# Router sums partly on TensorE, paced W1 gathers, and reordered loads in a transformer block with a routed FFN

**Profile.** One profiled execution on the slowest core, in us unless ns is written; L12 is line 12 of the kernel. 1 busy time (PEld: TensorE's weight loads), 2 busy tenths in 40 slices (PEclk: granted clock), 3 DMA queues, 4 the chain that ended last, 5 costly groups with the idle time before them and its releaser, 6 DMA issues.

```text
span 2857.8 us, 57645 instructions; the slowest of 8 cores (2847.2 to 2857.8 us)
## 1 busy us (share of the span) xinstructions
PE 2740.8 (96%) x18322; PEld 1527.4 (53%) x18322; DVE 1539.8 (54%) x3097; ACT 1217.6 (43%) x2117; POOL 554.8 (19%) x307
## 2 busy tenths in 40 slices
PE   4999999999999999968999999999889999999999
PEld 2666666667777777633444444444334444444444
DVE  6666666556666666664655455555533333333333
ACT  2777777776777777633444444444300000000000
POOL 2111111003444444441000000000121111111111
PEclk9999999999999999989999999999989999999999
DMA  9655555466767677687262444255744544444443
GB/s 206 181 148 147 144 146 144 97 145 186 212 218 210 212 226 222 179 186 160 89 147 85 116 118 119 89 130 129 173 178 174 176 173 171 170 171 172 173 171 126
DMA packets 349503, 458.63 MB, mean 160 GB/s; under 512 B 210320, under 2 KB 282272, under 8 KB 336928
## 3 DMA queue, kind: packets, MB, share of 16 engines
q1 hardware_dynamic: 327552, 395.41, 46.9%
q0 software_dynamic: 12448, 25.97, 6.1%
q10 hardware_dynamic: 9216, 33.56, 2.9%
HBM read 249.64 MB, written 180.36 MB: 150 GB/s over the span
## 4 chain that ended last, share of the span: by engine, by line
PE 92%; DMA 3%; DVE 2%; issue 1%; ACT 1%; POOL 1%; SPq 0%; DVEq 0%; ACTq 0%; POOLq 0%
PE pc L1286 22%; PE pc L1222 13%; PE pc L1325 12%; PE pc L1333 11%; PE pc L1240 7%; PE pc L1214 6%; PE pf L1139 4%; PE pf L1095 4%; PE pa L1333 4%; PE pa L1286 4%; PE pa L1159 2%; PE pa L1115 2%; DMA hscr<-arena 2%; DMA arena<-x 1%; ACT arena L517 1%
## 5 line engine op out<-in xcount | busy, mean ns | idle before, releaser
L517 ACT ACTIVATE arena<-pf 128x512 bf16<-128x512 f32 x1024 | 602.7, 597 | 264.3 <-PE pf L1139 147.7
L1286 PE MATMUL pc<-arena 128*128 128x512 bf16 x3072 | 688.4, 380 | 21.5 <-DVE arena L956 18.9
L1286 PEld LDWEIGHTS pc<-arena 128*128 128x128 bf16 x3072 | 300.9, 98 | 388.3 <-issue 30.3
L1222 PE MATMUL pc<-arena 128*128 128x256 bf16 x3584 | 464.2, 273 | 32.8 <-DMA arena<-arena 30.3
L1222 PEld LDWEIGHTS pc<-arena 128*128 128x128 bf16 x3584 | 349.8, 98 | 98.0 <-issue 34.5
L1047 DVE SCALAR_TENSOR_TENSOR arena<-pc,arena 128x512 f32<-128x512 f32 x192 | 132.8, 692 | 432.8 <-PE pc L1325 268.1
L1325 PE MATMUL pc<-arena 128*128 128x512 bf16 x1536 | 344.3, 381 | 15.3 <-DVE arena L1000 14.3
L1333 PE MATMUL pc<-arena 128*128 128x512 bf16 x1536 | 342.4, 379 | 3.0 <-DMA arena<-w,idxw 2.5
L962 DVE SCALAR_TENSOR_TENSOR arena<-pc,arena 128x512 bf16<-128x512 f32 x256 | 176.9, 691 | 282.2 <-ACT arena L602 162.2
L1480 POOL TENSOR_TENSOR arena<-arena,ctxT 128x1024 f32<-128x1024 f32 x64 | 150.2, 2367 | 611.5 <-DMA arena<-x1scr 611.5
L1240 PE MATMUL pc<-arena 128*128 128x512 bf16 x1024 | 265.6, 379 | 0.8 <-DMA arena<-arena 0.4
(11 more groups left out here) (101 smaller groups left out, 2837.1 us busy)
## 6 DMA issues: line engine op xcount, KB each, us to landing
arena<-x SPq DMA_DIRECT2D x64, 1024.0 KB, 6.3
hscr<-arena SPq DMA_DIRECT2D x128, 512.0 KB, 3.1
arena<-hscr SPq DMA_DIRECT2D x64, 1024.0 KB, 5.4
x1scr<-arena SPq DMA_DIRECT2D x32, 1024.0 KB, 4.5
arena<-x1scr SPq DMA_DIRECT2D x32, 1024.0 KB, 9.5
out<-arena ACTq DMA_DIRECT2D x64, 512.0 KB, 4.6
xqscr<-arena SPq DMA_DIRECT2D x16, 1792.0 KB, 7.4
arena<-xqscr SPq DMA_DIRECT2D x16, 1792.0 KB, 10.5
```

Source lines behind the costliest of these rows:

```text
L517: act.activation(qk[f % 4][:, h * 512:h * 512 + 512], PF[:, h * 512:h * 512 + 512], AF.Exp).then_inc(s_exp, 1)
L1222: i_m = pe.matmul(bank[:, jj * 256:(jj + 1) * 256], wt[:, dc, c:c + 128], xt[:, dc, :], start=(first and dc == 0 and jj == 0), stop=(dc == ...
L1286: i_m = pe.matmul(bank, wt[:, dc, :], mv[:, dc, :], start=(first and dc == 0), stop=(dc == 3), skip_group_check=True)
```

**Old kernel.**

| what | value |
|---|---|
| time, median of 3 runs | 2860.71 us (2857.14 to 2861.9) |
| the profiled execution's own time | 2859.34 us |
| its span on the slowest core | 2857.8 us (cores: 2847.2 to 2857.8) |
| mean granted TensorE clock | 0.989 to 0.990 of full speed on all cores |
| TensorE busy | 2740.8 us, 96% |
| VectorE, ScalarE, GpSimd busy | 54%, 43%, 19% |
| DMA | 458.63 MB, mean 160 GB/s |

**Task.**

```python
def layer(x):                       # x: (8, 8192, 1024)
    y = layernorm(x)
    q, k, v = y @ Wq + bq, y @ Wk + bk, y @ Wv + bv       # 16 heads of 64
    qp, kp = exp(q @ wq_feat), exp(k @ wk_feat)           # 256 features
    D_inv = 1 / (einsum('bnhf,bhf->bnh', qp, kp.sum(1)) + 1e-6)
    context = einsum('bnhf,bnhd->bhfd', kp, v)
    out = einsum('bnhf,bhfd,bnh->bnhd', qp, context, D_inv)
    x = x + out @ Wproj + bproj
    y = layernorm(x)
    top1 = argmax(y.mean(axis=1) @ Wr + br, axis=-1)      # one expert per sequence
    h = relu(y @ W1[top1] + b1[top1])                     # 1024 -> 4096
    return x + h @ W2[top1] + b2[top1]                    # 4096 -> 1024
```

**Modification.**

- The last 256 tokens' part of the router's sum is no longer added by GpSimd: TensorE sums it from the normalized bf16 tokens with a column of ones, into the same PSUM columns as the sum of the rest.
- The router's first index is that of half rows: the first W1 block comes in two halves. W1's layout in DRAM is by quadrants, and the first two groups of a unit wait for the gathered block only, the combined ones later.
- From the fourth block on a W1 gather also waits for the units of the first product; the order of the first 32 units interleaves two token blocks for 11 instead of 8 W1 blocks.
- W2's last block has a place of its own and is gathered ahead of the others. W2 and hidden-value combining for the first unit of the second product move ahead of it; its residual is loaded earlier, in two parts. Hidden values have four store buffers instead of three.
- At the beginning Wv's quarters load in the order in which they are multiplied, the first of them earlier; the statistics of pieces 4 and 5 move from unit 1 to unit 2, and 6 and 7 to unit 3.

```diff
-    arena = sb("arena", [128, 99392], BF16)
+    arena = sb("arena", [128, 102400], BF16)
...
+    w2blk = wblk[0:15] + [bvw(196608, 128, 2048)]
+
+    w1q = [{n: w[:, 512 * i:512 * i + 512].rearrange("p (dc f) -> p dc f", f=128)
+            for i, n in enumerate(("11", "12", "21", "22"))} for w in wblk]
...
-    hst = [bvw(184320 + 4096 * i, 128, 2048) for i in range(3)]
+    hst = [bvw(o, 128, 2048) for o in (184320, 188416, 192512, 200704)]
...
-    U1 = [(k, j) for j in range(8) for k in (0, 1)]
-    U1 += [(k, j) for k in (0, 1) for j in range(8, 16)]
+    U1 = [(k, j) for j in range(11) for k in (0, 1)]
+    U1 += [(k, j) for k in (0, 1) for j in range(11, 16)]
...
         def ldx1(g):
             if g >= 3:
                 sp.wait_ge(s_ost[g % 3], 32 * (g // 3))
+            elif g == 0:
+
+                sp.wait_ge(s_h11, NU1)
+                sp.wait_ge(s_h12, NU1 - 1)
+                sp.wait_ge(s_h22, NU1 - 1)
+                sp.dma_start(out=o_t[0][:, 0:D], in_=x1_scr[0:128, :]).then_inc(s_ldx1[0], 16)
+                sp.dma_start(out=o_t[0][:, D:2 * D], in_=x1_scr[128:256, :]
+                             ).then_inc(s_ldx1t, 16)
+                return
...
+            if u == NU1 - 1:
+                ldx1(0)
             sp.wait_ge(s_relu, min(3 * (u + 1) + 1, 3 * NU1))
...
-        ldx1(0)
         ldh0(1)
...
-        def wcombine(W, s_in):
-
-            dve.wait_ge(s_in[0], 16)
-            dve.wait_ge(s_in[1], 16)
+        def wcombine(W, s_in, order):
+
+            dve.wait_ge(s_in[order[0]], 16)
+            dve.wait_ge(s_in[order[1]], 16)
...
-                if T == 0 and i == 2:
-                    statsA(2, range(4))
-                if T < 2 and i == 4:
-                    ln_nmr(2 + 2 * T)
-                if T < 2 and i == 5:
-                    statsA(3 + 2 * T, range(4))
-                if T in (1, 2) and i == 0:
-                    ln_nmr(1 + 2 * T)
+                if T == 0 and i in (2, 3):
+                    statsA(2, (2 * i - 4, 2 * i - 3))
+                if T == 0 and i == 4:
+                    ln_nmr(2)
+                if T == 0 and i >= 4:
+                    statsA(3, (i - 4,))
                 if T == 1 and i == 0:
-                    wcombine(WB, s_wv)
-                if T == 1 and i == 2:
-                    statsA(4, range(4))
+                    ln_nmr(3)
+                    wcombine(WB, s_wv, (0, 2, 3, 1))
+                if T in (2, 3):
+                    if i == 0:
+                        statsA(2 * T, range(4))
+                    if i == 2:
+                        ln_nmr(2 * T)
+                    if i == 3:
+                        statsA(2 * T + 1, range(4))
+                    if i == 6:
+                        ln_nmr(2 * T + 1)
...
-        for step in range(4):
-            y_combine(0, step)
-
...
-        dve.tensor_scalar(idxw[:, :], dsc[:, 105:106], 2048.0, iotap[:, :], ALU.mult, ALU.add
+        dve.tensor_scalar(idxh[:, :], dsc[:, 105:106], 4096.0, iotap[:, 1:2], ALU.mult, ALU.add
                           ).then_inc(s_idx, 1)
...
         for step in range(4):
-            y_combine(1, step)
+            y_combine(0, step)
+        y_combine(1, 0)
...
                 h_relu(q, 0, 0, s_h11)
+                if q == 0:
+                    for step in range(1, 4):
+                        y_combine(1, step)
...
-                for j in range(16):
-                    if q == POS[NTP - 1, j] + 4:
+                for j in range(13):
+                    if q == POS[NTP - 1, j] + (4 if j < 10 else 3):
                         w2_combine(j)
...
         h_combine(0, 0)
-        for j in range(16):
-            if POS[NTP - 1, j] + 4 >= NU1:
-                w2_combine(j)
+        h_combine(0, 1)
+        w2_combine(13)
+        h_combine(0, 2)
+        h_combine(0, 3)
+        w2_combine(14)
+        w2_combine(15)
...
-                dve.wait_ge(s_b2, 2 * (q + 1))
+                dve.wait_ge(s_b2, 2 * q + 1)
                 dve.wait_ge(s_q[1], q + 1)
                 o_add(q, 0, 0, bX[q % 2], s_oA)
-                h_combine(q, 1)
+                if q >= 1:
+                    h_combine(q, 1)
...
-        pe.wait_ge(s_ysum, 2 * NH)
+        pe.wait_ge(s_ysum, 2 * (NH - 1))
         pe.wait_ge(s_ms, 5)
         for c in range(8):
             i_r = pe.matmul(PF[:, c:c + 1], ysum[:, c * 128:(c + 1) * 128], onesf[:, 0:1],
-                            start=(c == 0), stop=True, skip_group_check=True)
+                            start=(c == 0), stop=False, skip_group_check=True)
+
+        for t in range(2):
+            pe.wait_ge(s_ap[1], 2 * (NH - 1) + t + 1)
+            for c in range(8):
+                i_r = pe.matmul(PF[:, c:c + 1],
+                                xn[1][:, t * D + c * 128:t * D + c * 128 + 128], onesb[:, :],
+                                start=False, stop=(t == 1), skip_group_check=True)
...
-                if k == 0:
+                if q == 0:
+                    pe.wait_ge(s_gw1h, 16)
+                elif k == 0:
+                    pe.wait_ge(s_gw1[j % 4], 16 * (j // 4 + 1))
+                if j == 0:
+                    pe.wait_ge(s_ldy[b], 64 * (k // 2 + 1))
+                if q >= 2:
+                    pe.wait_ge(s_h21, q - 1)
+                group1(bX[q % 2], True, w1q[j]["11"], yraw[b][:, 0:4, 0:512], s_p[1])
+                if q >= 2:
+                    pe.wait_ge(s_h11, q - 1)
+                group1(bZ[q % 2], True, w1q[j]["12"], yraw[b][:, 4:8, 0:512], s_p[2])
...
+                if k == 0:
                     pe.wait_ge(s_wcomb, j + 1)
                 if j == 0:
                     pe.wait_ge(s_ycomb, 4 * (k + 1))
...
-        for b in range(2):
-            pool.wait_ge(s_tx[b], 16)
-        for i, (q, r, cc) in enumerate(QUAD):
+        QUADV = (("11", 0, 0), ("12", 512, 0), ("21", 0, 512), ("22", 512, 512))
+        for i, (q, r, cc) in enumerate(QUADV):
+            if i == 0:
+                pool.wait_ge(s_wk[3], 16)
+            if i == 1:
+                for b in range(2):
+                    pool.wait_ge(s_tx[b], 16)
...
-            if 0 <= T - 37 < NH:
+            if 0 <= T - 37 < NH - 1:
                 sum_y(T - 37)
...
-        gather_w(w1_d, 0, s_gw1[0])
+
+        for h in range(2):
+            pool.indirect_dma_start(out=wblk[0][:, 1024 * h:1024 * h + 1024], out_offset=None,
+                                    in_=w1_d.rearrange("r (h x) -> (r h) x", h=2),
+                                    in_offset=IndirectOffsetOnAxis(ap=idxh[:], axis=0),
+                                    element_offset=1024 * h
+                                    ).then_inc(s_gw1[0] if h else s_gw1h, 16)
...
                 pool.wait_ge(s_gw1[(j - 2) % 4], 16 * ((j - 2) // 4 + 1))
+                if j >= 3:
+                    pool.wait_ge(s_p[1], 3 * (j - 2) // 2)
             gather_w(w1_d, j, s_gw1[j % 4])
...
-        for j in range(16):
+
+        pool.wait_ge(s_p[3], POS[NTP - 1, 0] - 8)
+        gather_w(w2_d, 15, s_gw2l)
+        for j in range(15):
```

More of the change, by code:

```diff
@@ L76, in build_program @@
     bkc = sb("bkc", [128, 8], F32)
-    iotap = sb("iotap_s", [128, 1], F32)
+    iotap = sb("iotap_s", [128, 2], F32)
     rowc = sb("rowc_s", [128, NEXP], F32)
@@ L81, in build_program @@
     b1sel = sb("b1sel", [128, 32], F32)
+    onesb = sb("onesb", [128, 1], BF16)
     idxw = sb("idxw", [128, 1], I32)
+    idxh = sb("idxh", [128, 1], I32)
     idxb1 = sb("idxb1", [128, 1], I32)
@@ L222, in build_program @@
     s_gb2 = sem("s_gb2")
+    s_gw1h = sem("s_gw1_first_half")
     s_gw1 = [sem(f"s_gw1_{i}") for i in range(4)]
     s_gw2 = [sem(f"s_gw2_{i}") for i in range(4)]
+    s_gw2l = sem("s_gw2_last_block")
     s_wcomb = sem("s_w1_combined")
@@ L237, in build_program @@
     s_relu = sem("s_relu")
-    s_hst = [sem(f"s_hst{i}") for i in range(3)]
+    s_hst = [sem(f"s_hst{i}") for i in range(4)]
     s_ldh0 = [sem(f"s_ldh0_{i}") for i in range(2)]
@@ L242, in build_program @@
     s_ldx1 = [sem(f"s_ldx1{i}") for i in range(3)]
+    s_ldx1t = sem("s_ldx1_second_rows")
     s_b2 = sem("s_b2_added")
@@ L422, in hstored @@
             last = POS[g // 4, 15]
-            for r in range(3):
-                sp.wait_ge(s_hst[r], 16 * ((last - r) // 3 + 1))
+            for r in range(4):
+                sp.wait_ge(s_hst[r], 16 * ((last - r) // 4 + 1))
         def ldh0(g):
@@ L448, in ldx1 @@
                 sp.wait_ge(s_h21, NU1)
-                for r in range(3):
-                    sp.wait_ge(s_hst[r], 16 * ((NU1 - 1 - r) // 3 + 1))
+                for r in ((0,) if g == 1 else (1, 2)):
+                    sp.wait_ge(s_hst[r], 16 * (NU1 // 4))
             sp.dma_start(out=subs(o_t[g % 3]), in_=tok(x1_scr, g, 256)
@@ L466, in sp_prog @@
                          .rearrange("g p x -> p g x"),
-                         in_=hst[u % 3].rearrange("p (g x) -> p g x", x=512)
-                         ).then_inc(s_hst[u % 3], 16)
-        ldx1(0)
```

(102 more changed lines are left out.)

29 lines of the change are left out of this document (8 added, 21 removed).

**After the run.** The kernel now needs 0.98% less time.

| | before | changed |
|---|---|---|
| time of the slowest core | 2855.9 to 2861.9 us (five runs) | 2829.3 and 2832.2 us |
| ratio | | 0.9902, 95% interval 0.9885 to 0.9918 |
| gain, 2858 us (median before) times 1 less the ratio | | 28 us (23 to 33) |

The kernel is faster by 28 us, 1.0%, where 37 us were forecast.

What follows compares the result with a forecast made beforehand. The prediction took TensorE, busy 96% of the span, to bound the kernel almost everywhere. Its terms 7 + 10 + 8 + 12 = 37 us gave 2824 us, range 2811 to 2839.

Steps and rivals of the forecast that it cites:

- four standstills of TensorE: Beginning, router, first W1 blocks and change to the second layer: claimed to return 7, 10, 8 and 12 us.
- Beginning: Kernel start: TensorE's waits of 3.9 us for a Wv quarter and 5.2 us for a VectorE sum shrink; 7 us.
- a part for the last Wv quarter: Kernel start: weight combining still needs Wv's last quarter, so not all returns; 7 us taken with the slow restarts.
- Router: Router: 11.4 us wait for GpSimd's sum returns about 6 us, 10.9 us wait for W1 combining about 4; together 10.
- the price of the half block: First W1 block: first two groups need only half a block and no combining, so the 10.9 us wait shrinks about 4.
- First W1 blocks: First FFN product: pacing and a fourth store buffer should remove three waits behind W1 combining, 8.0 us; 8 us.
- Change to the second product: Between FFN products: of TensorE's 14.3 us wait, earlier residual, combining and last W2 block return about 12 us.
- The rival that would have made the kernel slower: First FFN product: paced W1 gathers start too late, eleven blocks cost 120 us, about 2944 us; chance of slower 0.03.

**Why the direction was right and the size too large.**

The prediction expected four standstills of TensorE to return 37 us. The kernel became 28 us faster (ratio 0.9902) because TensorE stands still for less time at these four places: in the median core 8.9 us less at the change to the second FFN product, 8.7 us around the router, 5.9 us in units 1 to 32 of the first FFN product and 1.6 us at the beginning. That TensorE is the bound, that the work between these places is unchanged and that all four places shrink was right. In the median core each of the four terms was too large, because a wait that the profile shows was taken to return almost whole, and what would meet the work that came earlier was not priced.

- **Beginning, forecast 7, measured 1.6: the step that failed most.** The waits on a Wv quarter and on a late VectorE sum did go, and 4.3 us returned after the first matmul. But Wv's first quarter, loaded earlier, shares the DMA engines with the transposes that the first matmul needs: the second of these landed 7.6 us after its issue instead of 4.7 us, and the first matmul started 2.7 us later (29.3 to 32.0 us). With that load held back again, and nothing else changed, it started at 29.0 us and the first feature product 2.9 us earlier (1.8 us against the earliest of six executions with the early load); the kernel's time did not differ measurably (2828.5 us). The rest of the term did not return because a wait of 6.2 us for the combining of Wv took the place of that for its quarter. The prediction kept back a part for the last Wv quarter, but on one core that had landed at 49.9 us, and VectorE began to combine at 51.4 us, after statistics, and took 6.9 us, slowed by GpSimd beside it.

- **Router, forecast 6 for the sum and 4 for the first W1 block.** From the last output projection to the issue of the gather 7.8 us returned on every core (19.6 to 11.8 us), more than forecast: the two long additions of GpSimd left, and the f32 products overlap the last normalization. From there to the first FFN matmul 0.7 us returned in the median core (8.3 to 7.6 us): here it is the price of the half block that failed. The index now comes while the residual and the normalized tokens of the last 256 tokens, 1.5 MB, are still being stored. On the core with the longest wait 1.39 MB of SyncE's queue moved in the 5 us from 1249 us and nothing of the gather, which had been issued at 1247.8 us. With these stores left out the gather's issue to the first FFN matmul took 5.3 us, in six executions with them 6.4 to 7.7 us (medians), so they cost 1.1 to 2.4 us, and without them 3.0 of the 4 us would have returned. The stores come late because SyncE issues two transposes ahead of them, and the residual's is issued 6 to 9 us after it is finished; no run moved them forward. The Trainium skill, DMA: Bandwidth & Descriptors, section Queues, rings and completion order, says that a DMA engine takes turns between its queues packet by packet; the trace of that core does not show it in those 5 us, and the measurement decides, while on another core 0.47 MB of the gather and 0.20 MB of the stores moved in the same 5 us. Why the cores differ stays open.

- **First W1 blocks, forecast 8, measured 5.9.** The mechanism was right: stores of hidden values and gathers meet on the DMA, and VectorE waits for a free store buffer (8.9 to 23.8 us in that stretch over the cores before, nothing after). The prediction named pacing and a fourth buffer together. Taken apart, either one alone holds the units at 187.3 to 188.4 us, and with neither they take 190.9 us against 193.2 before; what gave the other 2.3 us was not taken apart. The size was read from the slowest core, where TensorE's three waits made 8.0 us; on the other seven they made 3.2 to 5.3 us. On that slowest core the term was too small: its stretch shrank by 11.8 us (199.2 to 187.3), since after two of the waits, of 3.9 and 3.2 us, the granted clock also stood at half, 1.2 of 2.4 GHz, for 3.4 us each. An estimate from these rows: 3.4 us at half clock cost 1.7 us, so waits and clock make 11.4 us.

- **Change to the second product, forecast 12, measured 8.9.** VectorE no longer waits for the residual, as forecast. Left out was that GpSimd's bias addition now runs beside VectorE's last W2 combining: two operations of 0.42 us took 2.56 and 2.38 us. With that addition cut to 8 columns the stretch took 13.0 instead of 17.0 us, which with the 25.9 us before would have been 12.9 us, the size forecast. The Trainium skill, SBUF — State Buffer, section Who interferes with whom, says that a VectorE instruction with two inputs in SBUF contends with a GpSimd instruction that reads SBUF, over a port pair that only one of them holds at a time; the trace agrees, each of the two operations outlasting one addition of about 2.5 us.

- **The rival that would have made the kernel slower** was that each paced gather comes too late, 120 us in all. It did not happen: units 1 to 32 take 187.3 us on every core of the changed kernel, and 187.3 to 188.4 us without pacing.

**What to carry to other kernels.**

A wait in the profile is not the price of its removal. Before pricing it, list what will run at that moment on the same DMA engines and the same memory ports once the work comes earlier, because work pulled forward meets other work; and look what the engine that ends the wait does just before. When a store queue and a gather collide, a deeper buffer for the store and a slower gather did the same job here; one of them was enough, and the buffer also helped in the last ten units, where pacing did not. Read the sizes from several cores, not only from the slowest one, and from several executions where a stretch varies.

**What the runs showed of the hardware.**

A gather of GpSimd that is issued 1.8 us after 1.5 MB of stores by SyncE sent its first packet 6.9 us after its issue on one core, when most of the stores were through, and 2.5 to 5.1 us on the others; with the stores left out it was 2.2 to 2.3 us on every core. Half a W1 block landed 5.1 us after its issue with the stores left out (median of five cores, 4.9 to 5.7 us), a whole one 6.0 us after it in the kernel before, where no store was under way (5.9 to 6.0 us), so halving it saves about 0.9 us. One load of a Wv quarter beside the first two transposes put off the landing of the second by 3 us, and with it the first matmul by 2.7 us. VectorE operations with two inputs, of 0.42 us and of 1.23 us, took 2.4 to 2.6 us and 2.0 us beside a GpSimd operation.
